# Denser first turns, evenly spread ternary preparation, ternary stores issued by SP

### What does this kernel compute?

```python
def attn(x, Wq, Wk, Wv, Wg, Wo, g_norm_w):      # 16 heads, DK 64, DV 128, chunks of 64
    q, k, v, g = x @ Wq, x @ Wk, x @ Wv, x @ Wg
    q, k = rope(q, k)
    # per chunk: o = (q*dq) @ S + ((q @ k.T) * Dmat) @ v ;  S = gC * S + (k*dkv).T @ v
    rms = o * rsqrt(mean(o * o) + 1e-5) * g_norm_w
    return (rms * g * sigmoid(g)) @ Wo

def weight_quant(w):
    scale = 1.0 / clip(mean(abs(w)), 1e-5)
    return clip(round(w * scale), -1, 1) / scale

def ffn(x, w1, conv_w, conv_b, w2):             # 1024 -> 4096 -> 1024
    h = act_quant(x) @ weight_quant(w1).T
    h = silu(depthwise_conv1d(h, conv_w, conv_b))
    return act_quant(h) @ weight_quant(w2).T

x = x + layernorm(attn(layernorm(x), ...))
x = x + layernorm(ffn(layernorm(x), ...))
```

### Which lines change?

The order of loads and of projections in the first turns, the places of the 128 preparation steps, and the engine that issues the ternary stores are changed. GN, the norm's weight, is multiplied in where OGT leaves PSUM and no longer into WO. The convolution's weights come ready laid out in one 128x128 tensor, and the two zero rows of `xq8` are stored from a row of zeros in place of a repeated 4-element piece.

```diff
-    psteps = [("abs", c) for c in range(32)]
-    for c in range(32):
-        psteps += [("abs", 32 + c), ("tern", c)]
-    psteps += [("tern", 32 + c) for c in range(32)]
-    PPER = 128 // NB
-    IS = (NB // 4, 3 * NB // 4)
+    LEAD = 2 if NB >= 32 else 0
+    IS = (NB // 4, NB // 2)
+    psteps = []
+    pslot = {}
+    for i in range(NB):
+        st_ = []
+        if LEAD <= i < NB // 4:
+            st_ += [(c, "abs", c) for c in spread(32, range(LEAD, NB // 4), i)]
+        if NB // 4 <= i < NB // 2:
+            r = spread(32, range(NB // 4, NB // 2), i)
+            st_ += [((c - r[0] + 0.5) / len(r), "abs", 32 + c) for c in r]
+        if NB // 4 <= i:
+            r = spread(64, range(NB // 4, NB), i)
+            st_ += [((c - r[0] + 0.5) / len(r), "tern", c) for c in r]
+        st_ = [(kind, c) for _, kind, c in sorted(st_)]
+        for pos in range(4):
+            part = st_[len(st_) * pos // 4:len(st_) * (pos + 1) // 4]
+            pslot[(i, pos)] = range(len(psteps), len(psteps) + len(part))
+            psteps += part
...
     def attn_sync(s):
+        def store_to(n):
+            while stored[0] <= n:
+                kind, c = psteps[stored[0]]
+                if kind == "tern":
+                    s.wait_ge(v_tn, c + 1)
+                    s.dma_start(out=dwq[:, c * 512:(c + 1) * 512],
+                                in_=WT8[:].bitcast(BF16)).then_inc(d_w8, 16)
+                stored[0] += 1
...
         load_x(0)
+        (IDENT, GN, MSK, GC: after x of block 0, in place of ahead of it)
+        load_q(0)
         load_x(1)
-        load_q(0)
-        (CW, CB: two loads of 12 and 4 bytes a row)
+        s.dma_start(out=CWB[:], in_=din["cwb"]).then_inc(d_cw, 16)
...
+            store_w(i, 0)
             load_w(i, 2)
+            store_w(i, 1)
             if has(i + 2):
                 load_q(i + 2)
             load_w(i, 3)
+            store_w(i, 2)
             if has(i - 2):
                 s.wait_ge(v_xq, i - 1)
                 ...
+            store_w(i, 3)
...
     def attn_gpsimd(g):
-        (all five loads: WQ, WK, WV, WG, WO)
+        for k in range(3):              # WQ, WK, first half of WV
+            load_weights(k)
...
+            if i == -2:                 # after the statistics of block 0
+                load_weights(3)         # second half of WV
+            if i == -1:                 # after the statistics of block 1
+                for k in range(4, 7):   # WG in halves, WO
+                    load_weights(k)
...
     attn_tensor, attn_scalar: the last four projection groups (WG) of block 0
     follow the first eight of block 1
+            if i == 0:
+                for gi in range(8, 12):
+                    proj(0, gi)
...
     attn_scalar, prep:
-                else:
-                    s.wait_ge(v_tn, c + 1)
-                    s.dma_start(out=dwq[:, c * 512:(c + 1) * 512],
-                                in_=WT8[:].bitcast(BF16)).then_inc(d_w8, 16)
...
     attn_vector:
-            if i == 0:
-                v.wait_ge(d_w[4], 16)
-                for c in range(16):
-                    mm = v.tensor_scalar_mul(WO[:, c * 1024:(c + 1) * 1024], ..., GN[:, 0:1])
-                mm.then_inc(v_wo, 1)
```

More of the change, by code:

```diff
@@ L58, in build_program @@
             ("wo", [2 * D, D], F32), ("gnw", [DV, 1], F32),
-            ("w1t", [D, DH], F32), ("cw", [DH, 3], F32), ("cb", [DH, 1], F32),
+            ("w1t", [D, DH], F32), ("cwb", [128, 128], F32),
             ("w2t", [DH, D], F32), ("cq", [T, 512], F32),
@@ L81, in build_program @@
     WBIG = psb("WBIG", (128, 65536), BF16)
-    CW = psb("CW", (128, 96))
-    CB = psb("CB", (128, 32))
+    CWB = psb("CWB", (128, 128))
+    CW = CWB[:, 0:96]
+    CB = CWB[:, 96:128]
     ONESF = psb("ONESF", (128, 128))
@@ L132, in build_program @@
     d_const = sem("d_const")
-    d_w = [sem("d_wq"), sem("d_wk"), sem("d_wv"), sem("d_wg"), sem("d_wo")]
+    d_w = [sem("d_wq"), sem("d_wk"), sem("d_wv0"), sem("d_wv1"), sem("d_wg0"),
+           sem("d_wg1"), sem("d_wo")]
     d_x = [sem("d_x0"), sem("d_x1")]
     d_st, d_tq, d_tk = sem("d_st"), sem("d_tq"), sem("d_tk")
-    v_init, v_wo = sem("v_init"), sem("v_wo")
+    v_init = sem("v_init")
     v_l1, p_l1e, p_l1p, p_l1 = sem("v_l1"), sem("p_l1e"), sem("p_l1p"), sem("p_l1")
@@ L163, in wsrc, with spread @@
         return w2v[:, c - 32, :]
-    psteps = [("abs", c) for c in range(32)]
-    for c in range(32):
-        psteps += [("abs", 32 + c), ("tern", c)]
-    psteps += [("tern", 32 + c) for c in range(32)]
-    PPER = 128 // NB
-    IS = (NB // 4, 3 * NB // 4)
+    LEAD = 2 if NB >= 32 else 0
+    IS = (NB // 4, NB // 2)
+    def spread(total, turns, i):
+        j = i - turns[0]
+        return range(total * j // len(turns), total * (j + 1) // len(turns))
+    psteps = []
[15 more added lines that the diff above has]
+            psteps += part
     def prep_steps(i, pos):
[L173 to L176, removed]
+        return pslot.get((i, pos), range(0))
     def wst(n):
@@ L182, in build_program @@
                    (WV, 2048, 512, 2), (WK, 1024, 0, 1), (WK, 1024, 512, 1),
-                   (WV, 2048, 1024, 2), (WV, 2048, 1536, 2), (WG, 2048, 0, 3),
-                   (WG, 2048, 512, 3), (WG, 2048, 1024, 3), (WG, 2048, 1536, 3)]
+                   (WV, 2048, 1024, 3), (WV, 2048, 1536, 3), (WG, 2048, 0, 4),
+                   (WG, 2048, 512, 4), (WG, 2048, 1024, 5), (WG, 2048, 1536, 5)]
+    pj_n = {}
+    for i in range(-1, NB):
+        order = [(i + 1, gi) for gi in range(8)]
+        if i == 0:
+            order += [(0, gi) for gi in range(8, 12)]
+        if i >= 0:
+            order += [(i + 1, gi) for gi in range(8, 12)]
+        for key in order:
+            if key[0] < NB:
+                pj_n[key] = len(pj_n)
     W1F = WBIG[:, 0:16384].bitcast(F8)
@@ L207, in attn_sync, with store_w @@
     def attn_sync(s):
[L208 to L211, removed]
+        stored = [0]
+        def store_to(n):
[6 more added lines that the diff above has]
+                stored[0] += 1
+        def store_w(i, pos):
+            for n in prep_steps(i, pos):
+                store_to(n)
         def load_w(i, pos):
@@ L219, in load_w @@
                     else:
+                        store_to(n - 3)
                         s.wait_ge(v_tn, pc + 1)
@@ L238, in attn_sync @@
         load_x(0)
-        load_x(1)
-        load_q(0)
[L241 to L246, removed]
-        s.wait_ge(v_zr, 1)
[L248 to L255, removed]
+        s.dma_start(out=IDENT, in_=din["ident"]).then_inc(d_const, 16)
+        s.dma_start(out=GN, in_=din["gnw"]).then_inc(d_const, 16)
+        s.dma_start(out=MSK, in_=din["mask"]).then_inc(d_const, 16)
+        s.dma_start(out=GC, in_=din["gc"]).then_inc(d_const, 16)
+        load_q(0)
+        load_x(1)
+        s.dma_start(out=CWB[:], in_=din["cwb"]).then_inc(d_cw, 16)
+        s.wait_ge(v_zr, 1)
+        s.dma_start(out=dxq[0:1, :], in_=SBB[0:1, :]).then_inc(d_zr, 16)
+        s.dma_start(out=dxq[T + 1:T + 2, :], in_=SBB[1:2, :]).then_inc(d_zr, 16)
         for i in range(-1, NB + 2):
@@ L294, in attn_gpsimd, with load_weights @@
     def attn_gpsimd(g):
[L295 to L300, removed]
+        wsp = [(WQ, "wq", 1024, 0, 1024), (WK, "wk", 1024, 0, 1024),
+               (WV, "wv", 2048, 0, 1024), (WV, "wv", 2048, 1024, 2048),
+               (WG, "wg", 2048, 0, 1024), (WG, "wg", 2048, 1024, 2048),
+               (WO, "wo", 1024, 0, 1024)]
+        def load_weights(k):
+            dst, nm, w, lo, hi = wsp[k]
+            g.dma_start(out=dst.rearrange("p (c n) -> p c n", n=w)[:, :, lo:hi],
+                        in_=din[nm].rearrange("(c p) n -> p c n", p=128)[:, :, lo:hi]
                         ).then_inc(d_w[k], 16)
+        for k in range(3):
+            load_weights(k)
         g.wait_ge(v_init, 1)
@@ L368, in proj @@
             W, wm, off, wi = proj_groups[gi]
-            n = 12 * b + gi
+            n = pj_n[(b, gi)]
             if gi == 0:
@@ L402, in outs @@
             if g == 0:
-                t.wait_ge(a_pj, 12 * b + 8)
+                t.wait_ge(a_pj, pj_n[(b, 7)] + 1)
                 if b >= 1:
@@ L459, in wo @@
                 if b == 0:
-                    t.wait_ge(v_wo, 1)
+                    t.wait_ge(d_w[6], 16)
             for c in range(4 * k, 4 * k + 4):
@@ L519, in attn_tensor @@
                 wo(i - 1, 0)
-            if pj:
+            if i == 0:
+                for gi in range(8, 12):
+                    proj(0, gi)
+            if pj and i >= 0:
                 proj(i + 1, 8)
@@ L526, in attn_tensor @@
                 transp("q", i + 1, QR[:])
-                proj(i + 1, 9)
+                if i >= 0:
+                    proj(i + 1, 9)
             if wb:
@@ L539, in attn_tensor @@
                 transp("k", i + 1, KR[:, ((i + 1) % 2) * D:((i + 1) % 2 + 1) * D])
-                proj(i + 1, 11)
+                if i >= 0:
+                    proj(i + 1, 11)
```

(48 more changed lines are left out.)

### Where does the old version spend its time?

How to read it: one execution, slowest core, us unless ns; L and a number is a source line. 1 busy time by engine, 2 the same in 40 slices (tenths; PEclk the granted TensorE clock), 3 DMA queues, 4 the chain that set the end, 5 groups by cost and what they waited for, 6 DMA issues and landing times. The chain is left out here.

```text
span 2337.5 us, 37843 instructions; the slowest of 8 cores (2325.5 to 2337.5 us)
## 1 busy us (share of the span) xinstructions
PE 2044.8 (87%) x11906; PEld 1042.6 (45%) x11906; DVE 1673.5 (72%) x2425; ACT 1288.4 (55%) x1887; POOL 459.2 (20%) x590
## 2 busy tenths in 40 slices
PE   0369999999999999887885269989999999999997
PEld 0135555455455455443442144434444444444554
DVE  0057777888888888777875357677877787787875
ACT  0247777666667667554543166556656565655541
POOL 0013323333332332323332200000000000000102
PEclk9889999999999999999997689999999999999998
DMA  9943554465455455454445310101221211111123
GB/s 164 153 118 122 150 158 151 131 176 147 144 161 153 143 159 157 122 151 126 118 139 159 124 47 15 46 12 46 47 53 46 55 45 46 46 37 36 37 55 72
DMA packets 94590, 237.61 MB, mean 102 GB/s; under 512 B 18089, under 2 KB 26537, under 8 KB 94139
## 3 DMA queue, kind: packets, MB, share of 16 engines
q1 hardware_dynamic: 69707, 176.46, 24.0%
q0 software_dynamic: 15472, 50.34, 13.5%
q10 hardware_dynamic: 9216, 8.39, 1.1%
HBM read 201.60 MB, written 50.34 MB: 108 GB/s over the span
## 5 line engine op out<-in xcount | busy, mean ns | idle before, releaser
L377 PE MATMUL PS<-WBIG,XT 128*128 128x512 bf16 x3072 | 737.1, 386 | 3.9 <-DMA WBIG<-wg 2.4
L1045 PE MATMUL PS<-XQF,WBIG 128*128 128x512 bf16 (+2 forms) x2304 | 494.0, 359 | 14.3 <-DVE A L1195 13.6
L1062 PE MATMUL PS<-WBIG 128*128 128x512 fp8e4 (+2 forms) x2112 | 495.4, 379 | 6.0 <-DVE WBIG L1201 6.0
L377 PEld LDWEIGHTS PS<-WBIG,XT 128*128 128x128 bf16 x3072 | 292.9, 99 | 308.9 <-issue 25.0
L1171 DVE SCALAR_TENSOR_TENSOR A<-PS,CW,A 128x510 f32<-128x510 f32 (+2 forms) x288 | 198.0, 687 | 192.6 <-ACT A L1104 192.4
L1045 PEld LDWEIGHTS PS<-XQF,WBIG 128*128 128x128 fp8e4 x2304 | 222.7, 98 | 244.4 <-issue 33.8
L1062 PEld LDWEIGHTS PS<-WBIG 128*128 128x128 bf16 (+2 forms) x2112 | 224.2, 107 | 234.7 <-issue 12.4
L1104 ACT ACTIVATE A<-PS,CB,CW 128x510 f32<-128x510 f32 (+2 forms) x288 | 209.2, 726 | 213.0 <-PE PS L1045 212.9
L463 PE MATMUL PS<-WBIG,OGT 128*128 128x512 bf16 x1024 | 244.9, 384 | 1.7 <-ACT OGT L583 1.4
L561 ACT ACTIVATE VT<-PS 128x512 bf16<-128x512 f32 x128 | 76.2, 595 | 250.1 <-DVE WT L754 209.0
L1195 DVE SCALAR_TENSOR_TENSOR A<-PS,CW,A 128x510 f32<-128x510 f32 (+2 forms) x288 | 198.5, 689 | 17.7 <-DVE A L1171 0.5
(11 more groups left out here) (120 smaller groups left out, 2679.8 us busy)
## 6 DMA issues: line engine op xcount, KB each, us to landing
WST<-w1t SPq DMA_DIRECT2D x64, 512.0 KB, 6.3
WST<-w2t SPq DMA_DIRECT2D x64, 512.0 KB, 5.4
XL<-x SPq DMA_DIRECT2D x32, 512.0 KB, 8.1
XS<-x POOLq DMA_DIRECT2D x32, 512.0 KB, 5.8
x1s<-XS SPq DMA_DIRECT2D x32, 512.0 KB, 4.7
FFO<-x1s POOLq DMA_DIRECT2D x24, 512.0 KB, 5.5
y<-FFO SPq DMA_DIRECT2D x24, 512.0 KB, 2.6
CTB<-cq SPq DMA_DIRECT2D x32, 256.0 KB, 3.3
```

Of the source, the lines that this page charges most:

```text
L377: mm = t.matmul(bank(n % 3), XT[:, (b % 2) * D + c * 128: (b % 2) * D + (c + 1) * 128], W[:, c * wm + off:c * wm + off + 512], start=(c == ...
L1045: mm = t.matmul(hbank(st)[:, 0:n2], W1F[:, c * 4096 + k * 128: c * 4096 + (k + 1) * 128], xqf(w, c, 0, n2), start=(c == 0), stop=(c == 7))
L1062: mm = t.matmul(obank(o)[0:m, hf * 512:(hf + 1) * 512], ych(w, c, 128 * j, 128 * j + m), W2F[:, c * 1024 + hf * 512: c * 1024 + (hf + 1) * ...
```

### How fast was the old version?

| | before |
|---|---|
| time, median of 3 runs | 2338.71 us (2338.05 to 2338.89) |
| the profiled execution, its own time | 2339.1 us |
| span of its slowest core, core 3 | 2337.5 us |
| PE busy | 2044.8 us (87%) |
| DVE busy | 1673.5 us (72%) |
| ACT busy | 1288.4 us (55%) |
| POOL busy | 459.2 us (20%) |
| share of 16 DMA engines' time, 0 to 150 us: POOL's weight loads | 71.3% |
| the same: all that SP and ACT issue | 20.7% |
| packets under 512 B, 0 to 150 us | 9519 |
| issue to landing: convolution weights, their biases | 95.3 us, 110.1 us |

### Did it help?

The kernel now needs 4.4% less time.

| | before | after |
|---|---|---|
| time, median (4 executions each) | 2338.38 us | 2235.68 us (2234.03 to 2238.78) |
| ratio after to before | | 0.9563, 95% interval 0.9546 to 0.9579 |
| slowest core of the profiled execution | 2337.5 us | 2235.6 us (core 1) |

The change saves 102.7 us. In some executions the cores of one die, four or only two of them, run at a lower clock and take longer; an execution in which four do is left out of every ratio, and where two do the text says which times or cores it uses.

What follows compares the result with a forecast made beforehand. PE was taken to bound the retention stage wherever it is fed. 2338.7 - 40 (start) - 55 (turns 24 to 31) + 8 (losses) = 2252 us, with 2226 to 2285 us in 8 of 10 cases.

Steps and rivals of the forecast that it cites:

- The start: First turns: PE's waits of 69.9 us for the first normalized block and 34.0 us for K shrink; 40 us back.
- The mechanism named: At the start, block 0's statistics stand on POOL behind the issue of all weights; PE waits 69.9 us.
- the tiny packets: Start: thousands of tiny packets go, but weights must still arrive; no size of their own within the 40 us.
- Turns 24 to 31: Ternary stores make ACT wait for DVE, 74.5 us, and PE for ACT; SP as issuer and fewer tiles return 55 us.
- The drain of the last turns: From 1000 to 1300 us: about 25 of the 80 us lost are the last turns' drain, which stays.
- the two causes: Turns 24 to 31: SP issues the stores and DVE has 2.67 ternary tiles a turn, not 4; together 55 us.
- The losses: Turns 2 to 15: denser steps, and SP's loads queued behind waits for DVE, together lose 8 us.
- the first cause named: Turns 2 to 15: up to 6.67 steps a turn, not 4, over the same three buffers; part of 8 us lost.
- The second suspect: SP's loads of x and of the tables queue behind waits for DVE; part of 8 us lost.
- The way to the other side: SP blocked on ternary tiles delivers K tables or x late, 24 turns at 5 us: 120 us, 2364 us; slower 0.03.

### Why was the prediction right?

It said 2252 us, within 2226 to 2285 us; it came out at 2235.7 us. The sum was 40 us from the start, 55 us from turns 24 to 31, 8 us lost elsewhere. A turn here is PE's work on one block of 128 tokens, 32 of them, and a turn's mark is the one copy of the state that ACT makes in it.

**The main cause of the saving of 102.7 us** is that PE is fed in two stretches where it wasn't. The marks, as means over the cores, give 52.5 us up to turn 1 and 62.3 us in turns 24 to 31, less 11.3 us lost in turns 8 to 15; the other stretches add 1.2 us, which makes 104.7 us for the mean of the cores. What gated PE at the start was SP, held for 109 us in the issue of 4-byte and 8-byte pieces ahead of the first K tables, and POOL, which came to the first statistics at 65.7 us, behind the issue of the weight loads, and comes to them at 16.1 us now. What held PE in turns 24 to 31 was ACT, which waited 7.9 to 9.1 us a turn for DVE's ternary tile ahead of evictions that PE needed: PE stood idle for 44.0 us in seven turns, and for 3.6 us after the change.

**The start, estimated at 40 us, measured 52.5 (50.3 by turn 7).** The mechanism named, POOL's statistics behind the issue of all weights, holds: with all weight loads put back ahead of them PE's first work waited 81 us in place of 20, and turn 1 came 32 us later. The step that was mis-sized is that the tiny packets were taken as a side matter next to the weights' arrival ("the thousands of tiny packets go"). With them alone put back, turn 1 came 57 us later, more than the whole gain of the start: SP stood 107 us in the issue of the biases and of the first zero row, and the tables for the first K were issued at 117 us in place of 35. The two gates are in parallel branches. The block's norm opens the first projections, the K tables open the first scores, and opening one alone is worth little: opening only SP's gives 193.7 - 173.5 = 20 us by turn 1, opening only POOL's gives less than nothing (198.6 against 193.7). These two have the rest of the change in them, and with it block 0's last four projection groups stand later: with POOL's branch alone open PE had done 64 projection matmuls when it waited for K, against 88 before, and the 24 left for later are worth about the 4.9 us (5.7 us by an estimate from 8 of them in 1.89 us). Only the kernel that opens both gets the 52.5 us. A third piece had not been counted: the first two turns are kept free of preparation steps. With the old places of the steps turn 1 came 17 us later.

**Turns 24 to 31, estimated at 55 us, measured 62.3.** It was said that ACT, made to wait for DVE ahead of evictions, held up PE, that SP as issuer and fewer tiles a turn would end it, and that part of the gain would be clock. This holds: in seven of these turns PE's idle time fell by 40.4 us and its busy time by 17.5, with the granted clock up from 0.94 to 1.00; behind a stall of 4.84 us it was 0.50 for the next 3 us of PE's work. Three things were off. ACT's wait was said to be mostly at the first of a turn's four positions: in a turn of before it was 8.33 us at the first and 8.12 at the second, but PE stood for the first alone. The drain of the last turns was put at 25 of the 80 lost microseconds; of the drain only turn 31 lies in the window of that sum, and on the profiled cores it took 46.5 us before and 41.0 after, 7.6 us over a full turn of 33.4 in after. And the two causes were added as one: the spread alone brings 51.5 us, SP's issue alone 40.3, both 62.3. The spread takes the ternary tile away from the first position, where ACT's wait stood ahead of PE's next eviction; SP's issue takes the wait itself away. Either brings most of it. With the spread alone ACT still waited 7.34 us at the second position, and PE's waits behind the first were gone; the spread also brings fewer tiles a turn, and what that alone is worth wasn't measured.

**The losses, estimated at 8 us for turns 2 to 15, measured about 13.** Of these 11.3 us fell in turns 8 to 15, and the first cause named holds: up to 6.67 steps a turn over three buffers in place of 4. ACT waited 16 times, 30.8 us in all, for a tile of w2. With four steps a turn and everything else as changed, turns 8 to 15 took 20.9 us less, so the denser steps cost 20.9 us and SP's issue of the stores, a gain in these turns that the sum left out, gave 9.5 back. The second suspect, SP blocked behind ternary tiles, cost nothing at four steps a turn: with the old places and SP's issue, turns 8 to 23 were 18 us faster than before. At 6.67 steps, where SP stood 84.2 us for them, its part in the 20.9 us stays open; but with ACT as issuer these turns took 6.7 us more still.

**The way to the other side,** 5 us lost in each of 24 turns by SP's waits, which was to end at 2364 us (the two gains given back for 120 us, without the 8 us of the sum), didn't come about. Turns 16 to 31 take 34.4 us each, against the 34.3 us that PE needs at the rate of the best stretches of before.

What stays open: whether the change of stages (PE waits 34.2 us there for XQT, the feed-forward stage's first input, 36.3 before) can be hidden; how much of the start is due to the later place of block 0's last four projection groups and to the new order of the other loads, which weren't run alone; and whether it is the place or the number of the ternary tiles that counts in turns 24 to 31.

### What carries over to other kernels?

Look at how long each issue took in the queue's own timeline, not only at what a transfer moved: 16 KB in pieces of 4 bytes, behind 48 KB in pieces of 12, held an in-order issuer for 75 us, and everything that it was to issue next. Where two late arrivals gate the start in parallel, undo one at a time before you price either, since each may look worthless or look like the whole. An engine that evacuates PE's results should wait for nobody else's product: give the wait to an idle queue, or move the product behind the evictions; and spread loads to the rate at which the buffers come back, for 6.67 steps a turn cost 2.6 us a turn over four here.

### What did the hardware show that was not expected?

- The issue of a transfer in 4096 pieces took 75.08 us (before) and 54.19 us (small pieces put back) while the weight loads kept the DMA engines full, and 5.14 us in turn 3, when they had gone. The 4096 pieces of 12 bytes issued right ahead took 1.00, 0.54 and 0.41 us, and the 512 KB load right behind the 5.14 us took 5.29 us, where their median is 0.38 us. So the time falls on what stands behind many pieces, and not only on the transfer that is cut into them; what exactly is waited for isn't shown.
- A zero row of 2 KB written in 256 pieces of 8 bytes took 33.98 and 52.89 us to issue behind it, and the second such row, next in the queue, 0.59 and 2.71 us; as a whole row it took 0.37 us.
- POOL's fourth weight load was issued at 25.41 us, when the first had landed (25.1 us), and its fifth at 64.46 us, when the third had (64.2 us); POOL stood idle for 20.93 and 38.17 us ahead of them.
- Seven turns with one stall of about 5 us each cost 17.5 us beyond the stalls: PE's granted clock was 0.94 over them (0.50 in the 3 us of work behind a stall of 4.84 us, 1.00 again 6 us later), and the same matmuls were busy 252.1 us in place of 234.6.
